# The second feed-forward product of the last three groups in three fp32r passes instead of fp32

**Profile.** The page is one execution under the profiler, slowest core; times in us unless marked ns, Lnnn a source line. Parts: engine busy times, 40 slices in busy tenths (PEclk is TensorE's granted clock), DMA queues, the critical chain, the costliest instruction groups (busy, mean ns, idle before and its releaser), DMA issues.

```text
span 262.6 us, 6268 instructions
## 1 busy us (share of the span) xinstructions
PE 237.2 (90%) x2388; PEld 220.5 (84%) x2388; DVE 188.2 (72%) x368; ACT 150.1 (57%) x294; POOL 134.3 (51%) x209
## 2 busy tenths in 40 slices
PE   6669789977779799999999999999899999999990
PEld 6569579976769799999999999999799999999980
DVE  5478877879597674768896889787969848753516
ACT  3654646546574857485748574757566566345430
POOL 6548537779568364636583658375545615020000
PEclk9979999999999999999999999999999999999998
DMA  6693605642341404130414040514010010010111
GB/s 201 190 349 101 171 15 177 151 122 79 85 109 38 121 25 123 43 100 25 122 42 142 22 122 2 146 32 113 2 42 4 0 44 0 2 41 0 44 40 40
DMA packets 22398, 21.19 MB, mean 81 GB/s; under 512 B 3040, under 2 KB 22112, under 8 KB 22368
## 3 DMA queue, kind: packets, MB, share of 16 engines
q1 hardware_dynamic: 22368, 20.79, 27.3%
HBM read 7.47 MB, written 2.10 MB: 36 GB/s over the span
## 4 chain that ended last, share of the span: by engine, by line
PE 74%; DVE 18%; issue 4%; ACT 2%; POOL 1%; POOLq 0%; DVEq 0%
PE p_y L907 19%; PE p_g L825 6%; PE p_mm L825 6%; PE p_g L826 5%; PE p_g L827 5%; PE p_mm L826 5%; PE p_mm L827 5%; PE p_s L1014 4%; PE p_st L870 4%; PE p_t L834 3%; DVE row_max L722 3%; PE p_o L1036 2%; PE p_st L866 2%; PE p_o L1038 2%; DVE prob L781 2%
## 5 line engine op out<-in xcount | busy, mean ns | idle before, releaser
L907 PE MATMUL p_y<-w_proj_raw,h_act 128*128 128x256 f32 x240 | 58.8, 384 | 0.0
L422 POOL TENSOR_TENSOR prob<-prob 128x512 f16<-128x512 f32 x32 | 38.7, 1208 | 37.8 <-ACT prob L506 37.8
L722 DVE TENSOR_REDUCE row_max<-p_s 128x4 f32<-128x512 f32 x52 | 35.6, 684 | 17.9 <-PE p_s L1014 17.2
L506 ACT ACTIVATE prob<-p_st 128x512 f32<-128x512 f32 x64 | 38.1, 595 | 16.4 <-PE p_st L866 8.3
L907 PEld LDWEIGHTS p_y<-w_proj_raw,h_act 128*128 128x128 f32 x240 | 43.2, 190 | 4.6
L825 PE MATMUL p_g<-x_hi,w_fc_hi 128*128 128x256 f32 x128 | 39.3, 307 | 0.0
L826 PE MATMUL p_g<-x_lo,w_fc_hi 128*128 128x256 f32 x128 | 36.1, 282 | 0.0
L827 PE MATMUL p_g<-x_hi,w_fc_lo 128*128 128x256 f32 x128 | 36.1, 282 | 0.0
L546 ACT ACTIVATE h_act<-p_g 128x512 f32<-128x512 f32 x32 | 19.0, 595 | 29.1 <-PE p_g L827 29.1
L781 DVE TENSOR_TENSOR prob<-prob 128x512 f16<-128x512 f32 x32 | 26.7, 834 | 0.0
L825 PEld LDWEIGHTS p_g<-x_hi,w_fc_hi 128*128 128x128 f32 x128 | 24.3, 190 | 0.3
(11 more groups left out here) (131 smaller groups left out, 629.1 us busy)
## 6 DMA issues: line engine op xcount, KB each, us to landing
K<-parts SPq DMA_DIRECT2D x42, 128.0 KB, 2.4
Q<-parts SPq DMA_DIRECT2D x42, 128.0 KB, 2.4
ctx_raw<-ctx_t SPq DMA_DIRECT2D x8, 256.0 KB, 2.5
out<-X SPq DMA_DIRECT2D x7, 256.0 KB, 2.1
X<-x SPq DMA_DIRECT2D x1, 1024.0 KB, 7.4
w_fc_raw<-wfc_t SPq DMA_DIRECT2D x1, 1024.0 KB, 9.4
w_proj_raw<-wproj_t SPq DMA_DIRECT2D x1, 1024.0 KB, 8.3
X<-x SPq DMA_DIRECT2D x2, 256.0 KB, 3.6
```

Source lines behind the costliest of these rows:

```text
L422: nc.gpsimd.tensor_tensor(prob_lo[:, i % PB, :], prob[:, i % PB, :], prob_hi[:, i % PB, :], ALU.subtract).then_inc(plo_pool_done, 1)
L506: nc.scalar.activation(prob[:, i % PB, :], p_st[:, :], ACT.Exp, scale=SCALE).then_inc(exp_done, 1)
L722: nc.vector.tensor_reduce(row_max[:, n % 3, HQ * q:HQ * (q + 1)], scores(i), AX.X, ALU.max).then_inc(max_done, 1)
L907: return nc.tensor.matmul(y_bank(g, k), h_act[:, buf, j, S * k:S * (k + 1)], W_raw["proj"][:, 2 * i + j, :], start=2 * i + j == 0 and (k = ...
```

**Timings so far.**

| | before |
|---|---|
| time, median of 3 runs | 265.39 us (264.63 to 267.4) |
| profiled execution: time, span | 264.44 us, 262.6 us |
| TensorE, matmul and weight load | 237.2 us (90%), 220.5 us (84%) |
| VectorE | 188.2 us (72%) |
| ScalarE | 150.1 us (57%) |
| GpSimd | 134.3 us (51%) |
| chain that ended last, by engine | PE 74%, DVE 18%, issue 4%, ACT 2% |
| mean granted TensorE clock | 0.991 |
| VectorE busy in 180 to 200, 200 to 220, 220 to 240 us | 15.55, 14.92, 11.34 us |

**Reference program.**

```python
x = x + attention(layernorm(x), ctx)          # 16 heads of width 16, softmax over 128 keys
xn = layernorm(x)
h = square(relu(einsum('bsd,fd->bsf', xn, W_fc)))   # f = 1024
y = einsum('bsf,df->bsd', h, W_proj)                # the product that the change touches
# five steps: mem = 0.9 * mem + y - (mem > 1); spike = (mem_new > 1)
x = x + sum_of_spikes / 5
```

**Patch.** For blocks 20 to 30 (all of groups 5 and 6, and group 7 but for its last block) the second product is taken as three fp32r passes: high half of h by high half of W_proj, high by low, low by high. ScalarE squares once more into an fp32r tile (the high half), and VectorE subtracts that from the fp32 square into the low half. The stages from the second product on (`T_H`, `T_Y`, `T_LIF`, `T_FIN`) come two quarters later for groups 5, 6 and 7. W_proj is split once, at quarters 48 to 52, in four slices of 512 columns: ScalarE copies the high half and VectorE subtracts for the low half, into the space of W_q, W_k, W_v and the context's halves, whose last readers have then run. Blocks 0 to 19 and block 31 stay fp32.

```diff
--- before.py
+++ after.py
@@ -114,8 +114,10 @@
 
     FILL = T_G[0] - T_S1 - 2
     FILL_GROUPS = 3
-
-    QUARTERS = range(min(T_NORM1, T_CTX), (G - 1) * GQ + T_FIN + 1)
+    T_SPLIT_PROJ, H_SPLIT = 48, range(FI * (G - 3), FI * G - 1)
+    LEAD_H = [-2 if FI * g in H_SPLIT else 0 for g in range(G)]
+
+    QUARTERS = range(min(T_NORM1, T_CTX), (G - 1) * GQ + T_FIN + 3)
 
     def at(u, start, step, count):
 
@@ -191,8 +193,12 @@
         W_raw.update({n: sb(f"w_{n}_raw", [P, c, w], F32)[:, :, :] for n, c, w in w_sizes[4:]})
         W_hi = {n: sb(f"w_{n}_hi", [P, c, w], F32R) for n, c, w in w_sizes[0:5]}
         W_lo = {n: sb(f"w_{n}_lo", [P, c, w], F32R) for n, c, w in w_sizes[0:5]}
+        h_hi = sb("h_hi", [P, 2, 2, GT], F32R)
+        h_lo = sb("h_lo", [P, 2, 2, GT], F32R)
         WS = 512
         W_SLICES = C * F // WS
+        PROJ_HI = [a[:, :, :].rearrange("p c w -> p (c w)") for a in (W_hi["q"], W_lo["q"], W_hi["k"], W_lo["k"])]
+        PROJ_LO = [a[:, :, :].rearrange("p c w -> p (c w)") for a in (W_hi["v"], W_lo["v"], ctx_hi, ctx_lo)]
         bias_qk = sb("bias_qk", [P, 2 * C], F32)
         of_head = sb("of_head", [P, H8], F32)
         bias_v = sb("bias_v", [P, C], F32)
@@ -208,6 +214,10 @@
         rstd = sb("rstd", [P, 2, B], F32)
         shift = sb("shift", [P, 2, B], F32)
 
+
+        def proj_part(parts, f):
+
+            return parts[f * D // WS][:, f * D % WS:f * D % WS + D]
 
         p_s = pb("p_s", [P, HQ, S], F32)
         p_st = pb("p_st", [P, HQ * S], F32)
@@ -252,6 +262,7 @@
         w_hi_done = {n: sem(f"w_hi_{n}") for n, _, _ in w_sizes[0:5]}
         w_lo_done = {n: sem(f"w_lo_{n}") for n, _, _ in w_sizes[0:5]}
         ident_step, ident_done = sem("ident_step"), sem("ident_done")
+        proj_hi_done, proj_lo_done, sq_hi_done, h_lo_done = (sem(n) for n in ("proj_hi_done", "proj_lo_done", "sq_hi_done", "h_lo_done"))
         k_ones_done, v_ones_done = sem("k_ones_done"), sem("v_ones_done")
         norm_step = sem("norm_step")
         exponent_done, rstd_step, aggr1_done, aggr2_done = (sem(n) for n in ("exponent_done", "rstd_step", "aggr1_done", "aggr2_done"))
@@ -353,7 +364,7 @@
                     load_w("fc", wfc_t)
                 if u == T_PROJ:
                     load_w("proj", wproj_t)
-                g = group_at(u, T_FIN)
+                g = lead_at(u, T_FIN, LEAD_H)
                 if g is not None:
                     if g < G - 1:
                         sp.wait_ge(fin_done, g + 1)
@@ -510,9 +521,15 @@
 
                         i = FI * g + j
                         act.wait_ge(relu_done, i + 1)
+                        if i in H_SPLIT:
+
+                            if i - H_SPLIT[0] >= 2:
+                                act.wait_ge(h_done, i - 1)
+                            nc.scalar.activation(h_hi[:, i % 2, :, :], h_act[:, i % HBUF, :, :],
+                                                 ACT.Square).then_inc(sq_hi_done, 1)
                         nc.scalar.activation(h_act[:, i % HBUF, :, :], h_act[:, i % HBUF, :, :],
                                              ACT.Square).then_inc(sq_done, 1)
-                g = group_at(u, T_Y)
+                g = lead_at(u, T_Y, LEAD_H)
                 if g is not None and g < G - 1:
                     act.wait_ge(h_done, FI * (g + 1))
                     if g:
@@ -612,6 +629,13 @@
                     split_hi("o", 0)
                 if T_FC <= u < T_FC + W_SLICES:
                     split_hi("fc", u - T_FC)
+                if T_SPLIT_PROJ <= u < T_SPLIT_PROJ + W_SLICES:
+                    f = u - T_SPLIT_PROJ
+                    if f == 0:
+                        act.wait_ge(qk_done[0], G)
+                        act.wait_ge(qk_done[1], G)
+                        act.wait_ge(w_in["proj"], 16)
+                    copy(PROJ_HI[f], w_slice(W_raw, "proj", f)).then_inc(proj_hi_done, 1)
                 if u == T_NORM1:
                     split_hi("q", 0)
                 if u == T_QK[0]:
@@ -647,7 +671,7 @@
             def count_spikes(u):
 
                 for t in range(STEPS):
-                    g = group_at(u, T_LIF[t])
+                    g = lead_at(u, T_LIF[t], LEAD_H)
                     if g is None or g == G - 1:
                         continue
                     if t:
@@ -798,7 +822,25 @@
                     dve.wait_ge(o_read, n + 1)
                     nc.vector.tensor_tensor(att_heads, att_heads, inv_heads.unsqueeze(3).to_broadcast([P, 2, HB, DH]),
                                             ALU.mult).then_inc(att_done, 1)
+                for j in range(FI):
+                    g = group_at(u, T_G[j] + 2)
+                    if g is not None and FI * g + j in H_SPLIT:
+
+                        i = FI * g + j
+                        dve.wait_ge(sq_done, i + 1)
+                        dve.wait_ge(sq_hi_done, i - H_SPLIT[0] + 1)
+                        if i - H_SPLIT[0] >= 2:
+                            dve.wait_ge(h_done, i - 1)
+                        nc.vector.tensor_tensor(h_lo[:, i % 2, :, :], h_act[:, i % HBUF, :, :], h_hi[:, i % 2, :, :].bitcast(F32),
+                                                ALU.subtract).then_inc(h_lo_done, 1)
                 count_spikes(u)
+                if T_SPLIT_PROJ + 1 <= u < T_SPLIT_PROJ + 1 + W_SLICES:
+                    f = u - T_SPLIT_PROJ - 1
+                    if f == 0:
+                        dve.wait_ge(v_done, G)
+                    dve.wait_ge(proj_hi_done, f + 1)
+                    nc.vector.tensor_tensor(PROJ_LO[f], w_slice(W_raw, "proj", f), PROJ_HI[f].bitcast(F32),
+                                            ALU.subtract).then_inc(proj_lo_done, 1)
                 if u == T_QK[0] + 1:
                     split_lo("v", 0)
                 if u == T_WO:
@@ -890,7 +932,7 @@
                                                (x2_hi[:, c, :], x2_lo[:, c, :]), c == 0, c == C - 1)
                         last.then_inc(g_done, 1)
                 for i in range(FI):
-                    g = group_at(u, T_H[i])
+                    g = lead_at(u, T_H[i], LEAD_H)
                     if g is not None:
 
                         if g == 0 and i == 0:
@@ -898,16 +940,26 @@
                             pe.wait_ge(qk_r[0], C * (FILL_GROUPS - 1))
                         if i == 0 and g:
                             pe.wait_ge(y_done, g)
-                        pe.wait_ge(sq_done, FI * g + i + 1)
+                        if FI * g + i in H_SPLIT:
+                            if FI * g + i == H_SPLIT[0]:
+                                pe.wait_ge(proj_lo_done, W_SLICES)
+                            pe.wait_ge(h_lo_done, FI * g + i - H_SPLIT[0] + 1)
+                        else:
+                            pe.wait_ge(sq_done, FI * g + i + 1)
                         buf = (FI * g + i) % HBUF
 
 
                         def share(j, k):
 
-                            return nc.tensor.matmul(y_bank(g, k), h_act[:, buf, j, S * k:S * (k + 1)],
-                                                    W_raw["proj"][:, 2 * i + j, :],
-                                                    start=2 * i + j == 0 and (k == 0 or g == G - 1),
-                                                    stop=2 * i + j == FC - 1 and (k == GB - 1 or g == G - 1))
+                            first = 2 * i + j == 0 and (k == 0 or g == G - 1)
+                            last = 2 * i + j == FC - 1 and (k == GB - 1 or g == G - 1)
+                            toks = slice(S * k, S * (k + 1))
+                            if FI * g + i in H_SPLIT:
+                                half = (FI * g + i) % 2
+                                return product(y_bank(g, k), (h_hi[:, half, j, toks], h_lo[:, half, j, toks]),
+                                               (proj_part(PROJ_HI, 2 * i + j), proj_part(PROJ_LO, 2 * i + j)), first, last)
+                            return nc.tensor.matmul(y_bank(g, k), h_act[:, buf, j, toks],
+                                                    W_raw["proj"][:, 2 * i + j, :], start=first, stop=last)
 
                         if FI * g + i == FI * G - 1:
                             for k in range(GB):
```

**Estimate beforehand.** TensorE was taken to bound the kernel from the middle of group 5 to the end; 3.2 - 1.0 - 0.2 = 2.0 us less gave 263.4 us. A gain within 1% (2.65 us) was likeliest, with about 267 us the strongest slower case.

**Effect.** New time over old: 1.0076, so slower.

The changed kernel takes 267.43 us (median of 20 runs, 265.89 to 268.91) against 264.93 us for the kernel before (median of 20, 264.0 to 267.4): a ratio of 1.0076, 95% interval 1.0054 to 1.0099. It is slower, by about 2 us, where 2 us less was forecast.

What follows compares the result with a forecast made beforehand.

Steps and rivals of the forecast that it cites:

- Eleven blocks at 0.29 us less each, 3.2 us: Second product, blocks 20 to 30: twelve fp32r passes take 1.44 us instead of 1.73, saving 3.2 us on the path setting the end.
- the two quarters of delay cover the square and the subtraction: Blocks 20 to 30: the later second product leaves time for ScalarE's added square (626 ns each) and VectorE's low half.
- The split of W_proj reaches TensorE with 1.0 us: Quarters 48 to 52, where VectorE runs without idle time: of 2.7 us of subtractions about 1.0 us reaches TensorE.
- Taking the first of these blocks (block 20) out of quarter 61 costs 0.2 us, for want of filler: Moving block 20 from quarter 61 to 63 takes filler from two quarters, costing 0.2 us.
- VectorE has room from quarter 64 on: From quarter 64 attention has nearly ended, so VectorE can take the low halves; the split of W_fc took 0.68 us a slice.
- The strongest way to slower, about 267 us: Group 6's late counts, blocks 29 and 30's low halves and the split (up to 3.9 us) hold VectorE; end slips 1 to 2 us beyond the gain.

**Why the prediction was wrong.**

The forecast was 2.0 us faster, 263.4 us; the kernel became about 2 us slower, 267.43 us. In what follows a block is one of the 32 pieces, of 256 hidden features each, in which TensorE takes the second product; blocks 20 to 30 got the new form. A high square is ScalarE's extra square that writes the high half of h for a block, and the ring is the two tiles that hold these halves in turn.

**The main cause: the halves of h lie in tiles two deep, and the delay of the product by two quarters makes the square that refills a half wait for a product that TensorE takes in the same quarter.** With three buffers instead of two, and nothing else altered, the kernel takes 264.49 us, 0.9948 of the kernel before (0.9920 to 0.9975), where the change as made is at 1.0076 (1.0054 to 1.0099) and 1.0052 in a second set of runs. From the last fp32 block ahead of the change (block 19) to the first spike count of the last group the trace is 2.2 us shorter for it (43.13 against 45.37 us). ScalarE's high squares wait 8.7 us in eight waits in the changed kernel and not at all with three buffers. Since every engine takes its work in a fixed order, that wait is passed on: the copy of y behind it makes TensorE wait at each group's end, the copy of the attention result makes VectorE's low half of it and then the output product late, and at the very end the low half of block 30 holds up group 6's spike counts, so that the last counting starts 0.4 us later behind the start of the last block than in the kernel before or with three buffers (1.46 against 1.06 us).

The steps of the prediction, one by one:

- *Eleven blocks at 0.29 us less each, 3.2 us.* The price was right: twelve passes take 1.43 us in the trace after, 0.12 us each, against 1.73 us of a block in fp32. What failed is the assumption next to it, that the two quarters of delay cover the square and the subtraction. It counted the time from the square to the product and left out the way back, from the product to the square that overwrites the same half. This step is the main cause.
- *The split of W_proj reaches TensorE with 1.0 us.* Taking it out shortened the stretch from block 12 to block 19 by 0.65 us (39.96 to 39.30). The mechanism, one subtraction in the chain from the attention result over the row maximum to the next score product, was right and its size a little high. That the whole stretch grew by 0.94 us, near the 1.0 us, is partly luck: 0.28 us of it stay without the split.
- *Taking the first of these blocks (block 20) out of quarter 61 costs 0.2 us, for want of filler.* The delay alone, put on the fp32 kernel, lengthened the stretch behind block 19 by 1.0 us (44.16 to 45.16), though its whole time, 1.0011 of before (0.9981 to 1.0040), is not told from no change. The term was mis-sized, and its mechanism was only half seen: the block was filler for TensorE, and it also kept two of GpSimd's subtractions apart, so that VectorE's ran between them. Without it a subtraction and a spike count on VectorE took 1.60 and 1.52 us instead of 0.74 and 0.68 us, and one product 0.42 instead of 1.09 us, 1.0 us more together.
- *VectorE has room from quarter 64 on.* By busy time it has. By order it had not: with the eleven low halves left out, the stretch behind block 19 got 1.0 us shorter (45.37 to 44.36). Part of this is the same as the ring's cost, since the low halves came late because the squares did; the two are not to be added.
- *The strongest way to slower, about 267 us: late counts of group 6 with the low halves of blocks 29 and 30 between them, and the split exposed at up to 3.9 us.* That the measured 267.43 us lies near is luck. The late counts did happen, and in the traces they made 0.4 us at the end, but they were put down to VectorE's load and came from the squares' wait: with three buffers VectorE is done with group 6's counts 0.6 us before it can start on the last product, with block 30's low half still between them. The split cost 0.65 us.

The sum, from block 19 on: 44.16 less 3.2 is 41.0 us. The kernel with three buffers takes 43.13 us, 2.1 us more. Its trace shows TensorE waiting 1.5 us there, where attention ends: 0.5 us for the probabilities, as with the delay alone, and 1.0 us for the low half of the attention result. That low half comes on VectorE behind the two instructions that GpSimd doubles and behind a low half of h of 0.69 us, and starts 12.3 us after block 19 does, against 11.7 us with the delay alone. So about 1.0 of the 2.1 us is the delay's; the rest is put down to the work added to VectorE, which was not tried by itself with three buffers. The changed kernel adds 2.2 us of ring. From block 12 to block 19 the trace with three buffers takes 39.97 us against 39.02 us before, so its two stretches together are 0.1 us shorter than before: without the wait at the ring the rest of the change about breaks even there, and does not give the 2.0 us.

**What to carry to other kernels.**

When a stage is moved later, go round the whole ring of each buffer that it reads: the writer of the next use waits for the moved reader, so a delay of one block's length asks for one more buffer; here the missing one cost 2.2 us. In engines that work in order, price a wait by what stands behind it in the queue, and not by the slack of the waiting instruction itself. And a "cheap" delay takes filler out of an earlier stretch: look at what every engine, and not only TensorE, then does closer together.

**What the runs showed of the hardware.**

Some of VectorE's instructions with both inputs in SBUF took twice as long when GpSimd's subtraction ran at the same time: 1.60 and 1.53 us in the changed kernel for a subtraction and a spike count of 128x512, beside GpSimd instructions of 1.17 and 1.45 us, against 0.72 us (at 218.29 us) and 0.67 us for the same two instructions with none of GpSimd's beside them. Rows of VectorE and then of GpSimd, from the second trace of the changed kernel:

```profile
221.89 1.53 DVE L679 SCALAR_TENSOR_TENSOR spikes<-y_in,spikes 128x512 f32<-128x512 f32 x1
223.34 1.60 DVE L805 TENSOR_TENSOR prob<-prob 128x512 f16<-128x512 f32 x1
224.84 0.67 DVE L679 SCALAR_TENSOR_TENSOR spikes<-y_in,spikes 128x512 f32<-128x512 f32 x1
```

```profile
221.43 1.45 POOL L433 TENSOR_TENSOR prob<-prob 128x512 f16<-128x512 f32 x1
223.15 1.17 POOL L433 TENSOR_TENSOR prob<-prob 128x512 f16<-128x512 f32 x1 [0.28 <-ACT prob L517]
```

The Trainium skill's page "SBUF — State Buffer", section "Who interferes with whom", says that a VectorE instruction with two inputs in SBUF contends with a GpSimd instruction that reads SBUF; these rows agree, with about 0.9 us added to each of VectorE's.

Which of the two engines pays differs from trace to trace. In the kernel before, a GpSimd subtraction at 202.08 us and a spike count at 202.12 us took 1.04 and 1.55 us. With the split of W_proj left out of the changed kernel, the same two instructions at 202.31 and 202.34 us took 1.62 and 0.69 us. Rows of GpSimd and VectorE, first from the one trace, then from the other:

```profile
202.08 1.04 POOL L422 TENSOR_TENSOR prob<-prob 128x512 f16<-128x512 f32 x1 [1.98 <-ACT prob L506]
202.12 1.55 DVE L655 SCALAR_TENSOR_TENSOR spikes<-y_in,spikes 128x512 f32<-128x512 f32 x1
...
202.31 1.62 POOL L433 TENSOR_TENSOR prob<-prob 128x512 f16<-128x512 f32 x1 [2.00 <-ACT prob L517]
202.34 0.69 DVE L672 SCALAR_TENSOR_TENSOR spikes<-y_in,spikes 128x512 f32<-128x512 f32 x1
```
